# Two-layer graph network: three of four one-hot scalings of the first edge loop moved from VectorE to ScalarE

### What is the reference?

```python
xp = (x @ W).reshape(N, H, C)                      # N=3125, H=4, C=256
e = leaky_relu(a_src[src] + a_dst[dst], 0.2)       # one score per edge and head
ee = exp(e - segment_max(e, dst)[dst])
alpha = ee / segment_sum(ee, dst)[dst]
msgs = xp[src] * alpha[:, :, None]
out = relu(segment_sum(msgs, dst).reshape(N, H * C) + bias)
x = layernorm(x + out)
# second layer
msg = (x * rsqrt(deg_out)[:, None])[src] * c[:, None]
agg = segment_sum(msg, dst) * rsqrt(deg_in)[:, None]
x = layernorm(x + relu(agg @ W1 + b))
```

### What was edited?

In the first edge loop VectorE builds the one-hots of four visits as before and scales them for head 0 alone. ScalarE scales heads 1 to 3, each visit and head by an operation of its own on 128x64. A semaphore tells ScalarE that a batch is built, and another tells TensorE, visit by visit, that the three heads are scaled. The second edge loop is unchanged.

```diff
 # TensorE, per visit
                     if u % BATCH == 0:
                         eng.wait_ge(s[f"hots_ready{layer}"], u // BATCH + 1)
+                    if layer == 0:
+                        eng.wait_ge(s["hots_scaled"], u + 1)
                     eng.wait_ge(s[f"sums_taken{layer}"], u + 1)
 # ScalarE
+            for u in range(VISITS):
+                if u % BATCH == 0:
+                    eng.wait_ge(s["hots_built"], u // BATCH + 1)
+                slot = u % (2 * BATCH)
+                for h in range(1, H):
+                    ins = a.activation(hot_slots[:, slot, h * WIN:(h + 1) * WIN], hot_slots[:, slot, H * WIN:], ACT.Copy,
+                                       scale=valv[:, u, h:h + 1])
+                ins.then_inc(s["hots_scaled"], 1)
 # VectorE, build_hot
-                order.inc(v.tensor_tensor(hot, ...
+                built = order.inc if layer == 1 else (lambda ins: ins.then_inc(s["hots_built"], 1))
+                built(v.tensor_tensor(hot, ...
 # VectorE, scale_hot
-                eng.wait_ge(order.sem, order.value())
+                if layer == 0:
+                    eng.wait_ge(s["hots_built"], t + 1)
+                else:
+                    eng.wait_ge(order.sem, order.value())
...
                 if layer == 0:
-                    ins = v.tensor_tensor(hot_slots[:, at:at + BATCH, 0:H * WIN].rearrange("p s (h d) -> p s h d", h=H),
-                                          hot.unsqueeze(2).broadcast_to([P, BATCH, H, WIN]),
-                                          valv[:, u:u + BATCH, 0:H].unsqueeze(3).broadcast_to([P, BATCH, H, WIN]), ALU.mult)
+                    ins = v.tensor_tensor(hot_slots[:, at:at + BATCH, 0:WIN], hot,
+                                          valv[:, u:u + BATCH, 0:1].broadcast_to([P, BATCH, WIN]), ALU.mult)
```

More of the change, by code:

```diff
@@ L295, in gnn_kernel @@
             rows_in0 rows_in1 rows_in2 rows_in3 rows_in4 rows_in5 rows_in6 rows_in7
-            rows_used0 rows_used1 hots_ready0 hots_ready1 sums_taken0 sums_taken1
+            rows_used0 rows_used1 hots_built hots_scaled hots_ready0 hots_ready1 sums_taken0 sums_taken1
             bias0_in bias1_in columns_ready columns_spread self_in self_out dst_sq_in dst_sq_out self_ready
@@ L1128, in build_hot @@
                 u = t * BATCH
-                order.inc(v.tensor_tensor(hot, iota_f[:, 0:WIN].unsqueeze(1).broadcast_to([P, BATCH, WIN]),
+                built = order.inc if layer == 1 else (lambda ins: ins.then_inc(s["hots_built"], 1))
+                built(v.tensor_tensor(hot, iota_f[:, 0:WIN].unsqueeze(1).broadcast_to([P, BATCH, WIN]),
                                           relT[:, u:u + BATCH].unsqueeze(2).broadcast_to([P, BATCH, WIN]), ALU.is_equal))
             def scale_hot(layer, t):
-                eng.wait_ge(order.sem, order.value())
+                if layer == 0:
+                    eng.wait_ge(s["hots_built"], t + 1)
+                else:
+                    eng.wait_ge(order.sem, order.value())
                 at = (t % 2) * BATCH
```

### Where does the old version spend its time?

How to read it: one execution, slowest core, us unless ns; L and a number is a source line. 1 busy time by engine, 2 the same in 40 slices (tenths; PEclk the granted TensorE clock), 3 DMA queues, 4 the chain that set the end, 5 groups by cost and what they waited for, 6 DMA issues and landing times.

```text
span 2355.6 us, 33058 instructions
## 1 busy us (share of the span) xinstructions
PE 1819.3 (77%) x9816; PEld 941.6 (40%) x9816; DVE 1443.4 (61%) x3055; ACT 242.6 (10%) x413; POOL 1342.5 (57%) x1244
## 2 busy tenths in 40 slices
PE   1979999993577777777777999998777777777510
PEld 0744554552455655655553444443111112121110
DVE  7265555557877777777775333331666666666697
ACT  0010000002100000000003333331000000000033
POOL 2067777771477777777762222222777777777400
PEclk9979999996799999999997999999999999999855
DMA  4714333423499999999985444443999999999886
GB/s 147 236 30 106 106 97 90 120 57 151 160 336 333 329 333 323 335 325 328 340 306 148 140 141 140 143 136 127 352 359 356 357 356 356 346 356 350 292 225 167
DMA packets 191488, 555.57 MB, mean 236 GB/s; under 512 B 46530, under 2 KB 49730, under 8 KB 191340
## 3 DMA queue, kind: packets, MB, share of 16 engines
q0 software_dynamic: 136576, 413.57, 49.7%
q1 hardware_dynamic: 46508, 121.84, 17.4%
q10 hardware_dynamic: 8256, 18.40, 2.1%
HBM read 550.55 MB, written 52.43 MB: 256 GB/s over the span
## 4 chain that ended last, share of the span: by engine, by line
PE 44%; DMA 25%; DVE 10%; issue 10%; POOL 9%; ACT 1%; POOLq 0%; DVEq 0%; SPq 0%; ACTq 0%
PE psum L700 14%; PE psum L588 14%; DMA rows<-y_rows,row_index 12%; DMA rows<-xp_rows,row_index 12%; POOL rows L472 8%; PE psum L653 5%; PE psum L660 4%; PE psum L548 2%; DVE vals L1213 1%; DVE rows L1278 1%; DVE sums L1069 1%; DVE sums L909 1%; PE psum L690 1%; PE psum L607 1%; PE psum L597 1%
## 5 line engine op out<-in xcount | busy, mean ns | idle before, releaser
L1153 DVE TENSOR_TENSOR sums<-sums,psum 128x522 f32 (+1 forms) x880 | 609.0, 692 | 381.5 <-PE psum L660 210.0
L472 POOL DMA_INDIRECT rows<-xp_rows,row_index x440 | 488.9, 1111 | 213.9 <-issue 99.4
L653 PE MATMUL psum<-rows,hots 128*64 128x256 f32 x3520 | 474.1, 394 | 156.8 <-DMA rows<-xp_rows,row_index 114.4
L660 PE MATMUL psum<-rows,hots 128*64 128x512 f32 x1760 | 459.5, 614 | 133.6 <-DMA rows<-y_rows,row_index 125.5
L472 POOL DMA_INDIRECT rows<-y_rows,row_index x440 | 445.0, 1011 | 136.8 <-issue 94.8
L465 POOL DMA_INDIRECT sums<-source_scores,row_index x296 | 310.7, 1050 | 172.7 <-issue 89.9
L700 PE MATMUL psum<-Wt,hots 128*128 128x512 f32 x800 | 355.2, 598 | 0.0
L588 PE MATMUL psum<-Wt,rows 128*128 128x512 f32 x800 | 352.1, 598 | 0.0
L653 PEld LDWEIGHTS psum<-rows,hots 128*64 128x64 f32 x3520 | 263.1, 138 | 213.1 <-issue 117.5
L660 PEld LDWEIGHTS psum<-rows,hots 128*64 128x64 f32 x1760 | 110.5, 136 | 482.5 <-DVE sums L1153 244.6
L588 PEld LDWEIGHTS psum<-Wt,rows 128*128 128x128 f32 x800 | 151.4, 192 | 181.2 <-issue 181.2
(11 more groups left out here) (214 smaller groups left out, 1150.4 us busy)
## 6 DMA issues: line engine op xcount, KB each, us to landing
rows<-x_pairs SPq DMA_DIRECT2D x50, 512.0 KB, 5.5
rows<-xT SPq DMA_DIRECT2D x40, 512.0 KB, 4.2
xp_rows<-rows ACTq DMA_DIRECT2D x25, 512.0 KB, 4.9
rows<-xp_rows SPq DMA_DIRECT2D x50, 256.0 KB, 4.8
x_pairs<-rows SPq DMA_DIRECT2D x25, 512.0 KB, 3.0
y_rows<-sums SPq DMA_DIRECT2D x25, 512.0 KB, 2.6
out<-rows SPq DMA_DIRECT2D x48, 256.0 KB, 3.3
Wt<-W SPq DMA_DIRECT2D x2, 4096.0 KB, 15.4
```

What stands on the lines that cost most here:

```text
L472: gp.indirect_dma_start(row_ring[u % RING], None, table, bass.IndirectOffsetOnAxis(ap=row_index[:, u:u + 1], axis=0), bounds_check=NP - 1, ...
L653: pe.matmul(psum[f * WIN:(f + 1) * WIN, 2 * b, c * C:(c + 1) * C], hot_slots[:, slot, h * WIN:(h + 1) * WIN], row_ring[k][:, h * C:(h + 1) ...
L660: ins = pe.matmul(psum[f * WIN:(f + 1) * WIN, 2 * b, :], hot_slots[:, slot, 0:WIN], row_ring[k][:, f * 512:(f + 1) * 512], start=True, sto ...
L1153: v.tensor_tensor(to, to, psum_flat[:, at:at + wide], ALU.add).then_inc(s[f"sums_taken{layer}"], 1)
```

### How long did it take before?

| | |
|---|---|
| time, median of 3 runs | 2358.51 us (2358.5 to 2361.65) |
| profiled execution, its own time | 2357.44 us |
| its span in the profile | 2355.6 us |
| TensorE busy | 1819.3 us (77%) |
| VectorE busy | 1443.4 us (61%) |
| GpSimd busy | 1342.5 us (57%) |
| ScalarE busy | 242.6 us (10%) |
| chain that ended last, by engine | PE 44%, DMA 25%, DVE 10%, issue 10%, POOL 9%, ACT 1% |

### What did the forecast say?

The prediction took GpSimd's writing of gathers to pace the first edge loop; 440 visits at 0.105 us would give 46 us, of which it counted on 38 us, so 2320 us, in a range of 2307 to 2346 us.

### Faster or slower?

Run time went down by 1.8%.

The changed kernel takes 2317.82 us (median of 4 runs, 2316.88 to 2319.68) against 2358.89 us before (4 runs, 2358.5 to 2361.65). The ratio is 0.9824, 95% interval 0.9807 to 0.9841, so 41.1 us less. The profiled execution took 2318.3 us, with a span of 2316.5 us.

The account below looks back on a forecast made before the run.

Parts of the forecast that it names:

- The pace: First edge loop: gathers written by GpSimd set 1.41 us a visit against 1.31 us in the second; TensorE and VectorE do not.
- The cause: First edge loop: VectorE's 1.22 us four-head scaling possibly lengthens GpSimd's gathers, 1111 ns against 1011 ns in the second loop.
- The cost on ScalarE: First edge loop: three added 128x64 operations a visit, about 0.28 us each, 0.83 us together, below the 1.31 us cadence.
- TensorE's added wait: First edge loop: TensorE's wait for ScalarE's scaled heads should be met already; no size given.
- the slower outcome that was feared: ScalarE operations of 0.5 us set 1.5 us a visit; 440 visits lose 0.09 us each, near 2398 us; chance slower 0.08.
- The size: Gain expected in the first edge loop: 38 us, giving 2320 us.
- The sum: First edge loop reaching the second's cadence: 440 visits at 0.105 us, 46 us.
- some stretching: First edge loop: part of the lengthening of gathers was expected to stay after the change; no separate size given.
- the discount: First edge loop: 38 us counted on instead of 46 us, as VectorE's 522 columns a visit and some lengthening remain.

### Why was the prediction right?

The main cause is that GpSimd's gathers no longer stand still behind VectorE's wide scaling. Before, VectorE scaled four heads by one 128x1024 operation of 1.22 us, with both inputs in SBUF; a gather that GpSimd began while it ran, up to its last 0.1 us, finished only some 0.87 us after it ended. The first edge loop is paced by these gathers, one after another with a gap of 0.3 us. Beyond 1.00 us each, the 83 gathers held up by the wide scaling lost 43.3 us and 34 held up by the building of the one-hots 5.1 us; with the scaling cut to 128x256 and 0.42 us, 26 gathers lose 3.7 us. So the mean gather went from 1111 to 1009 ns, 44.8 us over 440 visits, the loop's gathers took 43.1 us less, and the kernel 41.1 us less (2358.89 to 2317.82 us).

Point by point:

- The pace. The forecast read from the stretches that the first loop makes a visit in 1.41 us and the second in 1.31 us, with gathers of the same size, and took the second as the mark that the first could reach. It reached 250 us / 190 = 1.32 us. That VectorE did not pace it by its busy time was right as well: when an extra 1.22 us operation per four visits, with one input in PSUM, was put on VectorE in the changed kernel, the kernel took 2318.04 us, as without it. For TensorE the same forecast rests on its busy time (78% before, 82% now); no run loaded it further.
- The cause. The forecast named the wide scaling as a candidate from one gather of 1.99 us beside it. The trace before bears it out: of 79 long gathers between 700 and 1100 us, 55 ended 0.86 to 0.88 us after a wide scaling and the other 24 as long after a build of the one-hots, which reads two inputs from SBUF too. The runs show it: an extra 128x1024 operation with both inputs in SBUF made the changed kernel take 2375.08 us, its twin of the same length with one input in PSUM 2318.04 us. So what counts is not that VectorE is busy but from where it reads; that the forecast did not say.
- The cost on ScalarE. Three operations of about 0.28 us were forecast for a visit; one measured 334 ns by itself, and they overlap, so that 1320 of them keep ScalarE busy 327.0 us, 0.25 us each. That stays below the pace. The forecast also held that TensorE's added wait would be met already: not quite, since TensorE's loading of the one-hots waited for ScalarE 65 times, 31.9 us in all. But with the three scalings left out the kernel took 2319.82 us, so neither costs time here, and the slower outcome that was feared (0.5 us an operation, 1.5 us a visit) did not occur.
- The size. The sum gave 46 us for reaching the second loop's pace and counted on 38 us, because VectorE's additions of 522 columns and some stretching would stay. The loop gave 43.1 us. The reason for the discount was wrong in one half: the additions read one input from PSUM and hold no gather up. Stretching does stay, behind the operations of 0.42 us (some 0.3 us had been estimated for the narrowed scaling), but it is only 3.7 us.

The Trainium skill, page "SBUF — State Buffer", section "Who interferes with whom", says that a VectorE instruction with two SBUF inputs contends with a GpSimd instruction that reads SBUF, while one with at most one SBUF input, outside the modes that use two ports, does not. The pair of runs agrees: 2375.08 against 2318.04 us, gathers of 1151 against 1009 ns. The page tells it of GpSimd instructions at large; that it holds for an indirect gather, whose row numbers lie in SBUF, is what these traces add.

Left open: whether the changed loop could go below 1.31 us a visit. GpSimd fills the time with gathers and gaps, and the DMA share is 0.97, so either may be the next limit; no run separated them.

### What carries over to other kernels?

Where GpSimd issues a stream of gathers and that stream sets the pace, compare the durations of its gathers, not only the counts of waits: a mean above the median (here 1111 against 1002 ns) is time lost inside the instruction, and it shows up as busy and not as waiting. Then look at which VectorE operations with both inputs in SBUF run beside them, and shorten the longest by moving work to ScalarE, or give it an input in PSUM if its data lie there anyway. Operations of VectorE with one of two inputs in PSUM, 0.70 and 1.22 us long here, held no gather up.

### What did the runs show of the hardware that was not expected?

A gather is held up by a VectorE operation with two SBUF inputs that is already running when it begins, and hardly holds one up itself. In the kernel before, between 700 and 1100 us, all 54 gathers that began 0.1 to 1.1 us after a 128x1024 scaling had begun were lengthened. Of the 33 scalings that began within the first 0.7 us of a gather none lengthened it, and they took 1.22 us as the others did. The order is not quite that of the recorded starts: the longest of all 110 scalings, three of 1.28 us, are those with a gather that began 0.02 us after them and yet took 1.00 us, so there the scaling seems to have waited, by some 0.06 us.

The Trainium skill, page "SBUF — State Buffer", section "SBUF: two separate sides", says of a VectorE operation with two SBUF inputs and a GpSimd operation that reads SBUF that whichever starts first gets the pair of ports that they share for the whole instruction, and that the other fully blocks. For the gather that comes second the trace agrees; for the operation that comes second it does not, since it lost at most some 0.06 us beside a gather of 1.00 us.

The constant 0.87 us from the operation's end to the gather's end, of 1.00 us for an undisturbed gather, suggests that the gather needs what VectorE holds some 0.13 us after its start, but not for all of its length; this is an estimate from the durations and was not tested by itself.
